# Routed experts of the second half: 16 tiles of 128 chosen tokens, moved by indirect DMA, in place of every token through all eight experts

**Profile.** How to read it: one execution, slowest core, us unless ns; L and a number is a source line. 1 busy time by engine, 2 the same in 40 slices (tenths; PEclk the granted TensorE clock), 3 DMA queues, 4 the chain that set the end, 5 groups by cost and what they waited for, 6 DMA issues and landing times. The chain is left out here.

```text
span 920.9 us, 13337 instructions
## 1 busy us (share of the span) xinstructions
PE 838.5 (91%) x5580; PEld 631.2 (69%) x5580; DVE 484.4 (53%) x795; ACT 268.1 (29%) x580; POOL 152.6 (17%) x164
## 2 busy tenths in 40 slices
PE   6999999989999899687889989896868999999988
PEld 3677677678566567576657868765656888767766
DVE  2242633633899989856607987773262111565220
ACT  1233233243433233244341121222422111313331
POOL 0315044040024406000002322100000222100000
PEclk9999999999999999798898999898779999999999
DMA  9512213210121100090102000000002002000000
GB/s 311 178 41 79 89 32 117 74 45 2 41 79 35 44 1 0 1 354 20 58 29 94 0 1 1 1 0 2 1 1 98 1 1 92 0 1 1 13 13 25
DMA packets 13237, 45.52 MB, mean 49 GB/s; under 512 B 2617, under 2 KB 5669, under 8 KB 12281
## 3 DMA queue, kind: packets, MB, share of 16 engines
q1 hardware_dynamic: 12408, 44.63, 13.5%
q0 software_dynamic: 768, 0.04, 0.4%
HBM read 43.48 MB, written 1.15 MB: 48 GB/s over the span
## 5 line engine op out<-in xcount | busy, mean ns | idle before, releaser
L699 PE MATMUL ps<-yT,arena 128*128 128x272 f32 x576 | 146.9, 399 | 11.2 <-DVE arena L1949 9.1
L423 PE MATMUL ps<-arena 128*128 128x384 f32 x384 | 134.5, 493 | 9.1 <-DMA arena<-x_rest_dram 9.1
L699 PEld LDWEIGHTS ps<-yT,arena 128*128 128x128 f32 x576 | 110.6, 193 | 36.4 <-issue 9.1
L450 PE MATMUL ps<-arena 128*128 128x257 f32 x576 | 130.9, 385 | 4.4 <-ACT arena L1001 3.4
L450 PEld LDWEIGHTS ps<-arena 128*128 128x128 f32 x576 | 109.1, 191 | 27.4 <-ACT arena L1001 8.8
L423 PEld LDWEIGHTS ps<-arena 128*128 128x128 f32 x384 | 73.6, 192 | 58.9 <-issue 11.3
L1391 POOL TENSOR_TENSOR arena<-arena 128x272 f32<-128x272 f32 x64 | 51.3, 803 | 376.7 <-ACT arena L1197 366.5
L1949 DVE TENSOR_TENSOR arena<-arena,ps 128x272 f32<-128x272 f32 x72 | 31.3, 436 | 125.0 <-POOL arena L1391 76.4
L725 PE MATMUL ps<-arena 128*128 128x272 f32 x288 | 79.5, 401 | 1.6 <-DVE arena L1949 1.5
L1197 ACT ACTIVATE arena<-ps 128x272 f32<-128x272 f32 x72 | 28.3, 397 | 163.9 <-PE ps L699 163.9
L1001 ACT ACTIVATE arena<-ps 128x514 f32<-128x514 f32 x72 | 43.1, 600 | 89.4 <-PE ps L450 84.0
(11 more groups left out here) (284 smaller groups left out, 1195.1 us busy)
## 6 DMA issues: line engine op xcount, KB each, us to landing
arena<-x_main_dram SPq DMA_DIRECT2D x24, 768.0 KB
arena<-experts_dram SPq DMA_DIRECT2D x9, 768.0 KB, 11.9
arena<-weights_scratch SPq DMA_DIRECT2D x4, 1088.0 KB, 7.6
arena<-x_rest_dram SPq DMA_DIRECT2D x24, 114.0 KB
arena<-w_dram SPq DMA_DIRECT2D x2, 1024.0 KB, 6.5
out_dram<-hT SPq DMA_DIRECT2D x4, 272.0 KB, 2.8
wattn<-attn_qkvg_dram SPq DMA_DIRECT2D x1, 1024.0 KB, 9.8
wtok<-l_qkv_dram SPq DMA_DIRECT2D x1, 768.0 KB
```

The lines of the kernel that those rows point to most:

```text
L423: mm(ps[:, g % 2, 0:CONV_N], w_conv[:, kk, m * P:(m + 1) * P], x_main[r][:, kk, :], start=(kk == 0), stop=False)
L450: last = mm(ps[:, b + s, 0:KVN], patch_emb[:, kk, j * P:(j + 1) * P], w_kvc[:, kk, s, 0:KVN], start=(kk == 0), stop=(kk == 1))
L699: last = mm(ps[:, 2 + 2 * (n % 2) + w, 0:CH], w_exp[:, e, w, k, h * P:(h + 1) * P], yT[:, k, cols(s, c)], start=(k == 0), stop=(k == 1))
```

**Timings so far.**

- median of 3 runs: 914.62 us (912.88 to 920.13)
- profiled execution, its own time: 922.75 us
- its span: 920.9 us
- TensorE matmul busy: 838.5 us (91%)
- VectorE / ScalarE / GpSimd busy: 484.4 / 268.1 / 152.6 us
- mean granted TensorE clock: 0.954

**Computes.**

```python
logits = xf @ Wr.T + expert_bias                 # 8 experts
rw = softmax(logits)
topw, topi = top_k(rw, 2)
topw = softmax(topw)
combine = sum(one_hot(topi, 8) * topw[..., None], axis=1)
shared = swiglu(xf, sW1, sW2, sW3)
h = silu(einsum('td,efd->etf', xf, eW1)) * einsum('td,efd->etf', xf, eW3)
eo = einsum('etf,edf->etd', h, eW2)
moe_out = shared + einsum('te,etd->td', combine, eo)
# after it, on the whole width of the next two layers:
h = h + retention(layernorm(h))
h = h + relu(layernorm(h) @ ternary(W1) + b1) @ ternary(W2) + b2
```

**Modification.** The first half is left as it is. In the second, after the router, TensorE turns the tokens from channel-major to token-major, and matmuls with a triangular table count, for each chosen pair (token, expert), how many stand ahead of it. VectorE makes of this a slot for each pair, every expert beginning on a tile of 128, and the expert of each of the 16 tiles. GpSimd scatters the rows of the tokens to their slots in DRAM (10 indirect DMAs); each tile is then loaded, transposed, multiplied by the gate and up weights of its expert (their offset is read by TensorE into a register), multiplied and transposed, multiplied by the down weights and stored to DRAM. Another 10 indirect DMAs gather two rows for each token, and 20 matmuls with diagonals that hold the two weights sum them up back in channel-major form. The slots are zeroed at the start of the kernel. The shared expert keeps its four units. The first half's retention output and third norm go ahead of the tiles, half of its MLP goes between the tiles and the sum, the other half is cut finer between the steps of the second half's retention, and making the ternary weights goes beside the tiles. Some semaphores are merged.

```diff
+SLOT_TILES = NEXP + (2 * NH - NEXP) // P
+TOKENS = [(t, min(P, NH - t * P)) for t in range(5)]
...
+        slots_x = nc.dram_tensor("slots_x", (SLOT_TILES * P, C), F32, kind="Internal").ap()
+        slots_y = nc.dram_tensor("slots_y", (SLOT_TILES * P, C), F32, kind="Internal").ap()
+        zero_row = oT[:, 1, NT - C:NT]
+        pick = small[:, 440:450]
+        x_tok = qkv_of[1][:, 0:5 * C]
+        y_tok = qkv_of[1][:, 0:10 * C]
+        x_tile = [qkv_of[1][:, 10 * C + n * C:11 * C + n * C] for n in range(XRING)]
+        x_cols = [qkv_of[1][:, 14 * C + n * C:15 * C + n * C] for n in range(3)]
+        scaled = qkv_of[1][:, 10 * C:15 * C]
...
+            load(slots_x.rearrange("(j p) c -> p j c", p=P), zero_row.unsqueeze(1).to_broadcast([P, SLOT_TILES, C]),
+                 "zero_out")
...
+            sp.wait_ge(sem("cmb_used"), 1)
+            sp.dma_start(weights_dram.rearrange("o (e n) -> (o e) n", e=NEXP), cmbT[:, :]).then_inc(sem("cmb_out"), 16)
+            sp.wait_ge(sem("cmb_out"), 16)
+            for h in range(2):
+                half = slice(4 * NH * h, 4 * NH * (h + 1))
+                load(qkv_of[0][:, half], weights_dram[:, half].partition_broadcast(P), f"wbc_in{h}")
+            sp.wait_ge(sem("scattered"), 160)
+            for j in range(-6, SLOT_TILES + 3):
+                n = j + 6
+                if n < SLOT_TILES:
+                    after(sp, "x_turned", n - XRING + 1)
+                    load(x_tile[n % XRING], slots_x[n * P:(n + 1) * P, :], f"x_in{n % XRING}")
+                if 0 <= j < 4:
+                    sp.wait_ge(sem("att2_gated"), 2)
+                    w, half = j // 2, slice(1024 * (j % 2), 1024 * (j % 2 + 1))
+                    load(raw_f[w][:, half], a[f"w{w + 1}"][:, half], "w_f_in")
+                if j >= 3:
+                    n = j - 3
+                    sp.wait_ge(sem("y_tile"), n + 1)
+                    load(slots_y[n * P:(n + 1) * P, :], t_y[n % 2], f"y_out{n % 2}")
...
+            def token_major(s):
+                for t, n in TOKENS:
+                    c0 = s * NH + t * P
+                    for k in range(2):
+                        last = nc.tensor.transpose(ps[0:n, Y4[1 + t // 2], (t % 2) * C + k * P:(t % 2) * C + (k + 1) * P],
+                                                   yT[:, k, c0:c0 + n], ident[:, :])
+                    if t in (1, 3, 4):
+                        last.then_inc(sem("x_tok_ready"), 1)
+            def slot_counts():
+                mask = chosen
+                out_ = ps[:, Y4[0], 0:40]
+                mm(out_, earlier[:, :], mask, start=True, stop=False, skip_group_check=True)
+                for t in range(4):
+                    later = 4 - t
+                    mm(out_[:, 8 * t + 8:40].rearrange("p (n e) -> p n e", e=NEXP), avg[:, :],
+                       mask[:, 8 * t:8 * t + 8].unsqueeze(1).to_broadcast([P, later, NEXP]),
+                       start=False, stop=(t == 3), skip_group_check=True)
+                mm(ps[:, Y4[0], 40:80], avg[:, :], mask, start=True, stop=True,
+                   skip_group_check=True).then_inc(sem("counted"), 1)
+            def shared_expert(s):
+                base = NU * s
+                waits([("x_tok_used", 3), ("slots_ready", 1)])
+                for n in range(2, 6):
+                    if n < 4:
+                        pe.wait_ge(sem("eh_ready"), base + n - 1)
+                        gate_and_up(s, n)
+                    d = n - 2
+                    c, e, k = UNITS[d]
+                    pe.wait_ge(sem("eh_ready"), base + d + 1)
+                    for m in range(2):
+                        last = mm(ps[:, 6 * c + m, 0:CH], w_down(e, k, m), eh[d % 3], start=(k == 0), stop=(k == 1))
+                    last.then_inc(sem("edown"), 1)
+            def turn_x(j):
+                pe.wait_ge(sem(f"x_in{j % XRING}"), 32 * (ITERS * NCG // XRING) + 16 * (j // XRING + 1))
+                after(pe, "x_cols_ready", j)
+                for k in range(2):
+                    last = nc.tensor.transpose(ps[:, 0, k * P:(k + 1) * P], x_tile[j % XRING][:, k * P:(k + 1) * P],
+                                               ident[:, :])
+                last.then_inc(sem("x_turned"), 1)
+            def tile_gate_up(j, w):
+                pe.wait_ge(sem("x_cols_ready"), j + 1)
+                after(pe, "t_h_ready", j - 1)
+                for k in range(2):
+                    last = mm(ps[:, 2 + j % 2, :], x_cols[j % 3][:, k * P:(k + 1) * P],
+                              exp_flat[:, bass.ds(w + 512 * k, 512)], start=(k == 0), stop=(k == 1))
+                last.then_inc(sem("t_up_ready"), 1)
+            def turn_h(j):
+                pe.wait_ge(sem("t_h_ready"), j + 1)
+                after(pe, "t_hT_ready", j - 1)
+                for k in range(2):
+                    last = nc.tensor.transpose(ps[:, 6 + j % 2, k * P:(k + 1) * P], t_h[j % 2][:, k * P:(k + 1) * P],
+                                               ident[:, :])
+                last.then_inc(sem("h_turned"), 1)
+            def tile_down(j, w):
+                pe.wait_ge(sem("t_hT_ready"), j + 1)
+                after(pe, "y_tile", j - 1)
+                for k in range(2):
+                    last = mm(ps[:, 4 + j % 2, 0:C], t_hT[j % 2][:, k * P:(k + 1) * P],
+                              exp_flat[:, bass.ds(w + 1024 + C * k, C)], start=(k == 0), stop=(k == 1))
+                last.then_inc(sem("t_down_ready"), 1)
+            def expert_tiles(beside):
+                after(pe, *norm("ln3", 0, "out", 2))
+                pe.wait_ge(sem("tiles_ready"), 1)
+                turn_x(0)
+                turn_x(1)
+                w = {}
+                for j in range(SLOT_TILES + 2):
+                    if j < SLOT_TILES:
+                        w[j] = nc.tensor.value_load(tile_w[0:1, j:j + 1], min_val=0, max_val=(NEXP - 1) * EW)
+                        tile_gate_up(j, w[j])
+                    if j >= 2:
+                        tile_down(j - 2, w[j - 2])
+                    if 1 <= j <= SLOT_TILES:
+                        turn_h(j - 1)
+                    if j + 2 < SLOT_TILES:
+                        turn_x(j + 2)
+                    if j in beside:
+                        beside[j]()
+            def gather_experts():
+                pe.wait_ge(sem("gathered"), 160)
+                pe.wait_ge(sem("scaled_ready"), 1)
+                for m in range(2):
+                    for t, n in TOKENS:
+                        to = ps[:, 2 + m, t * P:t * P + n] if t < 4 else ps[:, 4 + m, 0:n]
+                        for k in range(2):
+                            i = 5 * k + t
+                            last = mm(to, y_tok[0:n, i * C + m * P:i * C + (m + 1) * P],
+                                      scaled[0:n, i * P:i * P + n], start=(k == 0), stop=(k == 1),
+                                      skip_group_check=True)
+                last.then_inc(sem("experts_summed"), 1)
...
             retention_scores_rest(0)
             router(1)
+            token_major(1)
             retention_weigh(0)
             retention_var(0)
+            slot_counts()
             first_expert(1)
-            combine(1)
-            experts(1)
+            shared_expert(1)
+            att2_output(0, Y4)
+            ln3_stats(0)
+            expert_tiles({9: ternary_gamma})
+            mlp_up(0, 0)
+            mlp_down(0, 0)
+            gather_experts()
             retention_stats(1)
-            ternary_gamma()
-            att2_output(0, Y4)
+            mlp_up(0, 1, range(0, 4))
             retention_qk(1, range(5))
-            ln3_stats(0)
             retention_v(1)
             retention_gate(1)
             retention_scores(1, 0)
-            mlp_up(0, 0)
+            mlp_up(0, 1, range(4, 8))
             retention_scores(1, 1)
-            mlp_down(0, 0)
+            mlp_down(0, 1, (0,))
             retention_scores_rest(1)
-            mlp_up(0, 1)
             retention_weigh(1)
-            mlp_down(0, 1, (0,))
+            mlp_down(0, 1, (1,))
             retention_var(1)
-            mlp_down(0, 1, (1,))
             att2_output(1, X4)
...
+            def token_major(s):
+                for b, (n, w) in enumerate(((P, 512), (P, 512), (32, C))):
+                    act.wait_ge(sem("x_tok_ready"), b + 1)
+                    A(x_tok[0:n, 512 * b:512 * b + w], ps[0:n, Y4[1 + b], 0:w],
+                      ACT.Copy).then_inc(sem("x_tok_used"), 1)
+            def expert_tiles():
+                def x_cols_evac(j):
+                    act.wait_ge(sem("x_turned"), j + 1)
+                    A(x_cols[j % 3], ps[:, 0, 0:C], ACT.Copy).then_inc(sem("x_cols_ready"), 1)
+                x_cols_evac(0)
+                x_cols_evac(1)
+                for j in range(SLOT_TILES + 1):
+                    if j < SLOT_TILES:
+                        act.wait_ge(sem("t_up_ready"), j + 1)
+                        after(act, "t_h_ready", j)
```

(183 more changed lines are left out.)

143 lines of the change are left out of this document (77 added, 66 removed).

**Forecast.** The prediction took TensorE to bound the kernel where the change acts. Its terms summed as -23 + 8 + 5 + 4 + 1 = -5 us, giving 909 us, with a range of 892 to 932 us.

**After the run.** The edit saved 1.3% of the run time.

The changed kernel took 906.01 us (median of 4 runs, 900.64 to 911.45) against 917.0 us for the kernel before beside it: a ratio of 0.9869, 95% interval 0.9827 to 0.9912, so about 12 us faster. The profiled executions have spans of 920.9 and 909.5 us, 11.4 us apart.

A forecast was written before the change was run, and what follows sets the result against it.

The forecast's parts named there:

- The removed work: Second half's experts: TensorE work falls from 96 to 76 us and a 3.1 us weight wait goes, 23 us less.
- The register reads: Tiles: reading the expert's weight offset into a register, with no row to size it, allowed 5 us over 16 tiles.
- The first half's output and norm with nothing beside them: Ahead of the tiles: they wait for first half's retention output and third norm, about 8 us; this hides the scatter.
- The gather: After the tiles: store, ten indirect DMAs and landing, some 18 us against 14 us of first half's MLP, 4 us more.
- The second half's retention with less to fill it: After the experts: less MLP is left as filler, but ternary work leaves VectorE there, 1 us more net.
- The other side: Scatter and gather: indirect DMAs of 2 us or more, waits, lower clock; 20 us more, 930 us; slower by over 1%: 0.24.

The follow-up runs named there:

- four other runs that keep the order of this part: The changed kernel with four more tiles (919.33 us), every scatter twice (909.38 us), ten more indirect DMAs in the gather (919.59 us), or constant weight offsets (908.75 us).

**Why the prediction was right in its time, and which of its terms were mis-sized.**

The prediction was 909 us, 5.6 us less than the 914.6 us of before, with a range of 892 to 932 us; the changed kernel took 906.0 us and the ratio was 0.9869, about 12 us less. Direction and range held.

**The main cause.** The time fell because TensorE, which bounds the experts, does less work there. The second half's experts took 105.0 us of the span before and 75.6 us after, 29.4 us less, while all the rest behind that point, with the same matmuls, took 17.2 us more. Two runs show that matmul work in this stage sets the time. With 20 tiles instead of 16, which adds nothing but work on empty slots, the ratio to the kernel before went from 0.9869 to 0.9983, and the tile stage grew by 11.6 us, close to 4 x 3.02 us. And the kernel before, with three routed experts left out in the second half and its order untouched, took 0.9669 of its time: 30.5 us of the 33 us of removed matmuls, against 12 of 29 us in the changed kernel. What the changed kernel keeps back is waits, and matmuls at a lower granted clock, in the work behind its experts.

**The removed work, 36 units at 2.67 us and a wait of 3.1 us (99 us) against 76 us of new work, 23 us.** Right in kind, too small: 29.4 us. The stage before was put too low: it took 105.0 us. A unit takes 2.75 us and not 2.67 us, since the 45 instructions of the row it was read from are all that reach into 10 us, and only 43.6 fit; that is 3 us. The first units also ran at a lower clock (0.83 from 700 to 710 us, and 0.94 from 703 us, from where the prediction had it full). The new work came out near 76 us with its parts wrong. A tile was put too dear, 3.3 us against 3.02 us, because its four transposes take 0.11 us each and not 0.2 us; yet the 16 tiles took 54.8 us for an expected 53 us, as the first of them ran at a low clock and four waits of 0.6 us stand at the two ends, where no other tile fills them. The shared expert took 14.2 us for 11 us. Turning and counting, 4.8 us of matmuls, lie in the part before, which grew by 0.9 us only.

**The register reads, allowed 5 us.** They cost nothing that shows: with constant offsets a tile still took 3.02 us, in the steady state TensorE has no idle time between tiles for them to fill, and the whole stage was 52.5 us against 53.1 to 54.8 us in three traces with reads.

**The first half's output and norm with nothing beside them, 8 us, and the scatter hidden under it.** Right in kind, too large as a wait. From the end of the shared expert to the first tile TensorE idles 3.9 us (11.77 us with 7.87 busy), 3.27 us of it for VectorE's norm. Then it ran the first two gate and up products at a lower granted clock, 3.77 and 2.79 us against 1.88 us for a later one, with the clock at 0.68 from 720 to 730 us; these 2.8 us more are counted with the tiles. The scatter had room: with each scatter issued twice, so that it ended 12.6 us later, the tiles began only 5.8 us later.

**The gather, 18 us against 14 us of MLP, 4 us.** The chain is right: from the store of the last tile at about 773.9 us to the first summing matmul is 16.8 us, and TensorE idles 2.3 us in that stretch. It is the tightest place of the change: ten more indirect DMAs in it cost 12.9 us in the trace and raised the ratio from 0.9869 to 1.0012. With the MLP put back to its old place TensorE waited 17.25 us there, and the ratio was 0.9981.

**The second half's retention with less to fill it, 1 us net.** This step failed; it is 11 us (17.2 less the 3.9 and 2.3 above), and 7.7 to 9.4 us by the traces of four other runs that keep the order of this part. Idle time is 5.5 us of it. The largest new piece is 4.2 us ahead of the output projection, 0.55 us before, for want of the MLP half that went to the gather. The rest is the same matmuls taking 5.4 us longer (2.2 to 3.9 us in those four), with the granted clock of the last stretch at 0.94 where it had been 0.99. For 3.1 us behind the 4.2 us of wait the clock was 0.51, and the projection took 5.42 us instead of 3.96 us. The prediction reasoned that the ternary work leaves VectorE there and so pays for the lost filler. The waits that came are at the ends of chains through VectorE and ScalarE, and the lighter VectorE did not pay for them. With the MLP in its old place the projection's wait was 0.55 us again and it took 3.96 us, and the 15.1 us of MLP moved into this part lengthened it by only 7.9 us, or 9.4 to 11.1 us against the four other traces. Some 2 us of the difference were idle time filled, the other 1.9 to 5.1 us faster matmuls at a clock of 0.99. So about half or more of what the missing filler costs is the clock, a term that the sum left out.

Taken together, the prediction gave back 8 + 5 + 4 + 1 = 18 us, and the rest of the kernel took 17.2 us more. That these two agree is luck: the reads and the norm were put too dear and the tail too cheap, and the errors cancel. What moved the result from 5 us to 12 us is the removed work, 29.4 us where the sum had 23.

**The other side, 930 us if each indirect DMA holds GpSimd for 2 us or more.** It did not come. The twenty took 0.86 to 1.2 us each. The run with ten more of them in the gather shows about what it would have been: 13 us more, no gain left. The Trainium skill, "SBUF — State Buffer", SBUF: two separate sides, warns that GpSimd cannot write the descriptors of its DMAs while VectorE runs an instruction in a two-port mode, which locks GpSimd out of the port pair that they share. VectorE was at work during both chains here, and no issue took over 1.21 us, against 0.96 us for the median one; in the other runs the longest was 1.48 us. So this case shows at most 0.5 us of it on a DMA.

**What stays open.** How much of the slower matmuls each idle piece causes was read for the output projection alone, and the clock was not held fixed in any run. Single traces of the same order differ by 3 us in the last stretch, so the run with doubled scatters, 5.8 us more wait at the tiles and 3.2 us more at the end, does not show that such a wait comes back later. The timed runs agree in kind: the mean granted clock was 0.946 to 0.954 in the four of the changed kernel and 0.952 to 0.964 in those of the kernel before.

**What to carry to other kernels.**

A sparse form of a dense stage on a busy TensorE is worth its removed matmuls less what its order costs. Here 29 us of work gave 12 us, since routing, scatter and gather force an order and take filler from somewhere else. Price a tile by its whole column count with transposes, from starts of instructions and not from a window's count, count tiles in the padded worst case (16 here for 8.5 tiles' worth of pairs; at 20 the gain was gone), and look for what will stand beside the gather and what then stands alone. An idle piece can cost more than its length, through the lower granted clock behind it: here 4.2 us of wait were followed by 1.5 us of slower matmuls, and 3.3 us ahead of the tiles by 2.8 us.

**What the runs showed of the hardware.**

Float32 transposes of 128 x 128 follow one another every 0.108 us, a fourth of the 0.43 us that gate and up matmuls of 512 columns need for one instruction, and are one instruction each. Reading a weight offset from SBUF into a TensorE register and using it in the address of the next matmuls does not show in a steady loop (3.02 us a tile with and without). Zeroing 2 MB of slots at the start raised the DMA share of the first 50 us from 0.66 to 0.80, and TensorE's first wait for its inputs was 10.3 us against 9.1 us; with 2.5 MB, in the run with 20 tiles, it was 9.0 us, so no cost of it shows.

An indirect DMA of 32 to 128 rows of 1 KB, issued one behind the other, holds GpSimd for 0.86 to 1.21 us here and starts 1.2 to 1.5 us after the one before it. TensorE's granted clock was 0.50 from 789.02 to 797.00 us, behind the 17.25 us wait of the run with the MLP in its old place, and the 40 summing matmuls took 9.35 us there instead of 5.15 us.
